# Straight-line gathers with fixed index columns, and visit codes in an SBUF table read at a runtime partition

## The chip, the cores and the metric

The kernel is one program on one core of a Trainium2 chip. The metric is the device time of one execution in microseconds (us). Engines are called PE (matmul; PEld is its weight load), DVE (vector), ACT (scalar), POOL (GpSimd) and SP (sync); a "q" behind the name means that engine's sequencer, which loads registers, branches, waits and issues.

## What is computed

A graph of 3125 nodes with 128 features and 100000 edges, sorted by their destination node `dst`. The reference, cut to what matters:

```
def gat_layer(h, src, dst, Ws, Wd, a_s, a_d, bias):        # 3 layers, relu between
    xs = (h @ Ws).reshape(N, 4, 32); xd = (h @ Wd).reshape(N, 4, 32)
    e  = leaky_relu(sum(xs * a_s)[src] + sum(xd * a_d)[dst], 0.2)
    ex = exp(e - segment_max(e, dst)[dst])
    alpha = ex / (segment_sum(ex, dst)[dst] + 1e-16)
    return segment_sum(xs[src] * alpha, dst) + bias

x = layernorm(x + gat(x))
# relation layer, 8 edge types
msg  = (x @ W[rel])[src] + bias_term[rel]
gate = sigmoid(sum(msg * gw[rel]) + gate_bias[rel])
x = layernorm(x + relu(segment_sum(msg * gate, dst) + x @ loop_weight))
```

## The kernel before, in words

**Groups, windows, visits.** The 100000 edges are cut into G = 196 groups of 512 (the last is padded). A group's 512 source rows are fetched from a table in HBM by four indirect DMAs of 128 rows each into one slot of a ring of 14 slots in SBUF. The nodes are cut into windows of 32. A *visit* is one pair (group, window) in which the group has edges; the program finds the pairs on the chip, since it has to work for any edge list. The number of visits is rounded up to a multiple of Q = 8. The inputs here have 293 visits, so 296 are run in each of the three attention layers and again in the relation layer.

**Visit codes.** Each visit is described by one integer: slot, group and window number. In the setup DVE computes the codes (lines 805 to 817) in blocks of 512, 4 per partition, from the running counts of visits per group; SP writes each block to `vis` in HBM (line 293), and DVE waits for the landing. In the visit loops each of PE, ACT and DVE reads the codes of the next visits from `vis` into its own registers (function `codes`, line 250; the load is line 252), since slots and windows are runtime addresses.

**Visit loops.** `visits(n, ...)` is the body of n visits. The first body has Q = 8 visits, then come one or two of 8, then the long loop with bodies of U = 16 visits, then a last one of 8: here 8 + 8 + 17 x 16 + 8. PE's long loop is line 600, ACT's 464, DVE's 967. A body begins with `codes`: PE reads 16 codes that begin 3 visits back, ACT 16 that begin one ahead, DVE 21 that begin 4 back. In a visit t, DVE adds the sums of visit t-4 into `acc` (863), compares destinations for t+1 (848), updates the running maximum (866, 887), makes the scores' mask for t+1 (854) and reduces the maximum (894). PE transposes the mask of t (549), multiplies the weights of t-3 with the gathered rows (561) and transposes the exponentials of t-2 (555). ACT copies the transposed weights (434), makes the relu of t+1 (422) and the exponentials of t (428, 429). The engines are coupled by semaphores only: `s_mask`, `s_sc`, `s_relu`, `s_max`, `s_p`, `s_pt`, `s_pc`, `s_sum`.

**Gathers.** POOL's `gather` (line 362) loops 14 times over the ring. Because the index column would be a runtime address inside the loop, each half iteration first copies 28 index columns into `idx_now` (368), waits for that copy (370), and then issues 7 groups x 4 indirect DMAs (375) with fixed columns of `idx_now`. Before each group it waits on `s_free` for its slot. SP follows: `landed(g)` waits for the four DMAs and tells DVE (301); `free(g-10)` waits until PE has done the last visit of group g-10 and frees the slot (303 to 306). The groups are so issued in order, at most 14 ahead of the freed ones.

**Around the loops.** A layer begins with a table of the layer's rows (PE 587, ACT 454, SP's DMAs `xtab<-stage`, line 322); POOL waits for the tables (`s_tab`) and in the first layer for the codes (`s_ready`). It ends when the last visit is added; then the result is normalised and transposed (921 to 988), and the next table is made. After the three layers come a layer norm, a table of 8 relation messages per node (`gtab`), and the relation layer: its gathers are the same function, its visits are plainer (PE 561 with `lmask`, DVE 1070 and 1076) and run in bodies of 8 (PE 665, DVE 1085); DVE reads 10 codes per body there and PE 8.

Of the kernel before, what the change touches and what calls it, by code (L numbers as in the profile page):

```python
# [6 lines left out]
I32 = mybir.dt.int32  # L20
# [5 lines left out]
P = 128  # L26
N = 3125
# [18 lines left out]
U = 2 * Q  # L46
# [13 lines left out]
HALF = RING // 2  # L60
# [5 lines left out]
VB = 512  # L66
VMAX = G * (N // W + 1) + 2 * VB
assert RING * ITS == G and LAG_ADD <= Q and PARTS * TP == NT and T0 * RW <= 512 and PAD_DST < NP and NWX >= NW


def build(nc, x, src, dst, et, Ws, Wd, att_s, att_d, gat_b, Wr, rel_b, gate_w, gate_b, loop_w, out):
    with ExitStack() as ctx:
        def sb(name, shape, dt=F32):
            return ctx.enter_context(nc.sbuf_tensor(name, shape, dt))
# [7 lines left out]
        vis = nc.dram_tensor("vis", (VMAX,), I32).ap()  # L82
# [12 lines left out]
        idx_now = sb("idx_now", [P, 2, HALF * J], I32)  # L95
# [32 lines left out]
        vcode = sb("vcode", [P, J], I32)  # L128
        vnum = sb("vnum", [P, J])
# [4 lines left out]
        ctl = sb("ctl", [1, 6], I32)  # L134
# [43 lines left out]
        s_code = sem("s_code")  # L178
        s_vis = sem("s_vis")
# [10 lines left out]
        s_idx = sem("s_idx")  # L190
# [46 lines left out]
        def counts(eng):  # L237

            eng.wait_ge(s_ctl, 1)
            n_visits = eng.value_load(ctl[0:1, 1:2], min_val=G, max_val=VMAX)  # L240
            tail = eng.value_load(ctl[0:1, 3:4], min_val=G - Q, max_val=VMAX - 2 * U)
            return n_visits, tail

        def bodies(eng):

            return (eng.value_load(ctl[0:1, 0:1], min_val=G // Q, max_val=VMAX // Q),
                    eng.value_load(ctl[0:1, 4:5], min_val=2, max_val=3),
                    eng.value_load(ctl[0:1, 5:6], min_val=(G // Q - 4) // 2, max_val=VMAX // U - 4))
# [25 lines left out]
        def _(sp):  # L274
# [13 lines left out]
            sp.wait_ge(s_ctl, 1)  # L288
            n_blocks = sp.value_load(ctl[0:1, 2:3], min_val=1, max_val=VMAX // VB)
            n_visits, _ = counts(sp)  # L290
# [51 lines left out]
        def _(pool):  # L342
# [6 lines left out]
            pool.iota(vnum[:], [[1, J]], base=0, channel_multiplier=J,  # L349
# [41 lines left out]
        def _(act):  # L391
# [11 lines left out]
            n_visits, tail = counts(act)  # L403
            _, n_lead, n_long = bodies(act)
# [45 lines left out]
            with act.Fori(0, L) as l:  # L450
# [8 lines left out]
                code = codes(act, ENG.Activation, 0, Q + 1)  # L459
# [7 lines left out]
                visits(Q, base + tail, codes(act, ENG.Activation, tail + 1, Q - 1), more=False)  # L467
# [37 lines left out]
        def _(pe):  # L505
# [34 lines left out]
            n_visits, tail = counts(pe)  # L540
            n_short, n_lead, n_long = bodies(pe)
# [36 lines left out]
            with pe.Fori(0, L) as l:  # L578
# [18 lines left out]
                visits(Q, base, codes(pe, ENG.PE, 0, Q - LAG_SUM), back=False)  # L597
# [524 lines left out]
```

## Time and profile before

| | |
|---|---|
| runs | 4613.94 us median of 3 (4611.2 to 4616.3) |
| profiled execution | span 4613.1 us from its first to its last instruction, 82769 instructions |
| time around that span | 0.8 us, median of the runs less span |
| POOL busy | 3145.6 us (68%), of it the gathers of line 375 2300.5 (x2352) and 761.4 (x784) |
| PE busy | 2705.6 us (59%) |
| DVE busy | 2471.2 us (54%) |
| ACT busy | 1878.1 us (41%) |
| DMA | 52 GB/s on average; the 16 engines' mean busy share is 0.2 |
| TensorE clock | mean granted share 0.779 |
| chain that ended last | issue 27%, POOL 23%, DVE 13%, PE 12%, DVEq 10%, ACTq 8% |

Busy times are of the engines proper: register loads, branches and waits of a sequencer are not in them, though the engine behind it may stand idle meanwhile ("issue"). In the 40 slices of the page the four gather stretches are seen as POOL's runs of 7s, parted by slices with 5, 4, 3 and 2: three attention layers and the relation layer.

### The profile page before, as it was taken

To read this page: it belongs to the slowest core of one execution; us is meant where nothing else is said; L and a number is where in the kernel's file an instruction comes from. 1 tells how busy PE (TensorE), PEld (TensorE's weight loads), DVE (VectorE), ACT (ScalarE), POOL (GpSimd) and SP (SyncE) were. 2 spreads that over 40 slices of the span, in tenths; PEclk is the share of its full clock that TensorE was granted. 3 is DMA by queue.
4 is the path that set the end of the run, shared out by engine and by line. 5 is a ranking of instruction groups with operands and counts; after the bars stand their busy time and mean duration, and the time that the engine had idled before them with its cause. 6 is when DMAs were issued, how large, how long until landed. Compare 5 with 4: busy or idle time off the path is not lost.

```text
span 4613.1 us, 82769 instructions
## 1 busy us (share of the span) xinstructions
PE 2705.6 (59%) x17143; PEld 2368.3 (51%) x17143; DVE 2471.2 (54%) x7319; ACT 1878.1 (41%) x3829; POOL 3145.6 (68%) x3276
## 2 busy tenths in 40 slices
PE   3666666666566666666656666666656454544444
PEld 2555555556455555555545555555544444444444
DVE  4566666666666556656666666666675222222224
ACT  1455555555455555555535555555554000000000
POOL 3777777775477777777367777777722777777774
PEclk7788888888788888888868888888877666666666
DMA  3222222221122222222122222222203111111111
GB/s 74 54 52 53 52 53 52 53 52 36 42 54 52 53 52 53 53 52 53 25 53 52 53 53 53 53 52 53 52 12 129 50 51 50 51 50 50 51 50 44
DMA packets 122027, 239.66 MB, mean 52 GB/s; under 512 B 51763, under 2 KB 66720, under 8 KB 121705
## 3 DMA queue, kind: packets, MB, share of 16 engines
q0 software_dynamic: 100352, 211.74, 19.6%
q1 hardware_dynamic: 18248, 22.62, 1.5%
q10 hardware_dynamic: 3104, 2.43, 0.2%
q14 instruction: 295, 2.41, 0.2%
q8 instruction: 28, 0.46, 0.0%
HBM read 216.77 MB, written 19.82 MB: 51 GB/s over the span
## 4 chain that ended last, share of the span: by engine, by line
issue 27%; POOL 23%; DVE 13%; PE 12%; DVEq 10%; ACTq 8%; DMA 3%; ACT 3%; SPq 1%; POOLq 0%
POOL ring L375 23%; ACTq L252 8%; PE bank L561 7%; DVEq L884 3%; DVE acc L863 3%; ACT pe_w L434 2%; PE bank L549 2%; PE bank L555 2%; DVE dist L848 2%; DMA ring<-gtab,idx_now 2%; DVE lmask L854 2%; DVEq L848 2%; DVE nmax L866 2%; DVE nmax_old L887 2%; DVEq L854 1%
## 5 line engine op out<-in xcount | busy, mean ns | idle before, releaser
L375 POOL DMA_INDIRECT ring<-xtab,idx_now x2352 | 2300.5, 978 | 763.2 <-issue 664.0
L561 PE MATMUL bank<-ring,pe_w 128*128 x7104 | 1123.5, 308 | 424.1 <-ACT pe_w L434 420.6
L561 PEld LDWEIGHTS bank<-ring,pe_w 128*128 128x128 f32 x7104 | 1001.9, 218 | 518.8 <-issue 518.2
L549 PE MATMUL bank<-ident,lmask 128*128 128x128 f32 x3552 | 639.1, 308 | 775.1 <-issue 435.2
L422 ACT ACTIVATE relu<-bank,ad 128x512 f32<-128x512 f32 x888 | 610.5, 688 | 901.1 <-PE bank L549 893.9
L375 POOL DMA_INDIRECT ring<-gtab,idx_now x784 | 761.4, 971 | 254.7 <-issue 215.8
L549 PEld LDWEIGHTS bank<-ident,lmask 128*128 128x128 f32 x3552 | 437.5, 155 | 925.9 <-DVE lmask L854 471.1
L894 DVE CUSTOM_DVE_ANT_0 nz<-bank,relu,nmax_old 128x512 f32<-128x512 f32 x888 | 662.3, 746 | 332.8 <-ACT relu L422 332.8
L561 PE MATMUL bank<-ring,lmask 128*128 x2368 | 502.9, 392 | 538.1 <-DVE lmask L1070 537.7
L561 PEld LDWEIGHTS bank<-ring,lmask 128*128 128x128 f32 x2368 | 456.4, 292 | 585.3 <-issue 581.3
L434 ACT COPY pe_w<-bank 128x512 f32<-128x512 f32 x888 | 513.0, 578 | 596.8 <-issue 393.7
L854 DVE TENSOR_TENSOR lmask<-ring,dist 128x512 f32<-128x512 f32 x888 | 615.5, 693 | 239.7 <-issue 239.7
L428 ACT ACTIVATE pt<-nz,nmax_new 128x512 f32<-128x512 f32 x888 | 632.2, 712 | 0.0
L555 PE MATMUL bank<-ident,pt 128*128 128x128 f32 x3552 | 582.6, 290 | 0.0
L863 DVE SCALAR_TENSOR_TENSOR acc<-acc,fade,bank 128x129 f32 x888 | 307.4, 346 | 437.3 <-issue 353.4
L555 PEld LDWEIGHTS bank<-ident,pt 128*128 128x128 f32 x3552 | 466.7, 153 | 0.0
L413 ACT COPY ring<-acc 32x640 f32<-32x640 f32 x40 | 29.5, 737 | 1046.8 <-DVE acc L1076 1040.3
L1070 DVE TENSOR_TENSOR lmask<-dst_e,node_no 128x512 f32 x296 | 205.2, 693 | 384.0 <-SPq L301 342.1
L848 DVE TENSOR_TENSOR dist<-dst_e,node_no 128x128 f32 x888 | 257.7, 290 | 65.7 <-issue 38.8
L1076 DVE TENSOR_TENSOR acc<-acc,bank 128x128 f32 x296 | 85.5, 289 | 366.6 <-issue 290.2
L429 ACT ACTIVATE fade<-nmax_old,nmax_new 128x1 f32<-128x1 f32 x888 | 251.0, 283 | 0.0
L360 POOL MEMSET acc<- 128x2580 f32 (+1 forms) x20 | 46.9, 2355 | 248.7 <-DVE ring L927 222.0
(129 smaller groups left out, 977.6 us busy)
## 6 DMA issues: line engine op xcount, KB each, us to landing
ring<-xtab,idx_now POOLq DMA_INDIRECT x2352
gtab<-ring SPq DMA_DIRECT2D x25, 512.0 KB, 2.6
ring<-gtab,idx_now POOLq DMA_INDIRECT x784
xtab<-stage SPq DMA_DIRECT2D x15, 332.5 KB, 3.8
out_dram<-x_nm SPq DMA_DIRECT2D x4, 384.0 KB
wr_sb<-in_L_gnn_W_dram ACTq DMA_DIRECT2D x1, 512.0 KB, 13.3
relb_bc<-in_L_gnn_bias_term_dram ACTq DMA_DIRECT2D x1, 512.0 KB, 14.1
gw_bc<-n_L_gnn_gate_weight_dram ACTq DMA_DIRECT2D x1, 512.0 KB, 11.9
```

Source lines behind the costliest of these rows:

```text
L252: _, got = nc.values_load_multi_w_load_instructions(vis[bass.ds(first, n)].rearrange("(a b) -> a b", a=1), engines=[kind], min_val=0, max_ ...
L375: pool.indirect_dma_start(ring[:, k, j, 0:width], None, table, bass.IndirectOffsetOnAxis(idx_now[:, half, at:at + 1], 0)).then_inc(s_row[k ...
L422: act.activation(relu4[:, b, :], ps_scores[b][:], ACT.Relu, bias=ad4[:, bass.ds(window_of(act, code), 1)], scale=4.0).then_inc(s_relu, 1)
L428: act.activation(pt[:, b, :], nz[:, b, :], ACT.Exp, bias=nmax_new[:, b:b + 1], scale=-1.0)
L434: act.copy(pe_w[:, b].rearrange("p j m -> p (j m)"), ps_w[b][:]).then_inc(s_pc, 1)
L549: last = pe.transpose(ps_scores[b][:, j * P:(j + 1) * P], lmask[:, b, j, :], ident[:])
L555: last = pe.transpose(ps_w[b][:, j * P:(j + 1) * P], pt[:, b, j * P:(j + 1) * P], ident[:])
L561: last = pe.matmul(ps_sum[b][:, 0:width], lhsT=weights[:, b, j, :], rhs=ring_flat[:, bass.ds(slot * (J * RW) + j * RW, width)], start=(j = ...
L848: dve.tensor_tensor(dist[:, b], d, n, ALU.not_equal)
L854: dve.tensor_tensor(lmask[:, b].rearrange("p j (h n) -> p j h n", h=H), rows.unsqueeze(3).to_broadcast([P, J, H, W]), dist[:, b].unsqueeze ...
L863: return dve.scalar_tensor_tensor(s, s, fade[:, k:k + 1], ps_sum[b][:, 0:AW], ALU.mult, ALU.add)
L894: dve.tensor_tensor_reduce(nz[:, b, :], ps_scores[b][:], relu4[:, b, :], -SLOPE / SHRINK, nmax_old[:, k:k + 1], ALU.add, ALU.min, nmax_new ...
```

## The change

1. `gather` is written out: all 196 groups x 4 indirect DMAs stand in the program as straight-line code with fixed columns of `idx_gat` or `idx_rel`. `idx_now`, its copies, the waits for them and the loop over the ring are gone. Each group still waits on `s_free`. The code stands twice, once inside the loop over the three layers and once for the relation layer.
2. The codes are kept in SBUF, in `vtab`: partition row p of page b holds 16 entries (`ROW_Q`), namely the codes of the 8 visits of body 128 b + p, with those of the 4 visits before and the 4 after them. The HBM buffer `vis`, SP's writes and DVE's wait for their landing are gone. A body reads its codes from one partition row at an offset fixed at build time, with the partition held in a register.
3. All visit loops have bodies of 8 visits; the bodies of 16 are gone, with the arithmetic on `ctl` that counted them and two of the register loads at the start. Here that is 37 bodies in each layer: a first, 35 in the loop, a last.
4. The table takes four column blocks of 4 entries, so the three wide DVE operations that make codes run four times for the one page that 37 bodies need. Each of them has 128 x 4 x 196 elements, as before.

```
+ROW_Q = 2 * Q
+PAGE = P * Q
+PAGES = (G * (N // W + 1) + Q + PAGE - 1) // PAGE
-        vis = nc.dram_tensor("vis", (VMAX,), I32).ap()
-        idx_now = sb("idx_now", [P, 2, HALF * J], I32)
-        vcode = sb("vcode", [P, J], I32)
-        vnum = sb("vnum", [P, J])
+        vtab = sb("vtab", [P, PAGES * ROW_Q], I32)
+        vnum = sb("vnum", [P, ROW_Q])
...
-        def codes(eng, kind, first, n):
+        def codes(eng, kind, body, first, n):
+            c = first + LAG_ADD
+            if isinstance(body, int):
+                row = vtab[body:body + 1, c:c + n]
+            else:
+                page = nc.s_assert_within(body >> (P.bit_length() - 1), 0, PAGES - 1, skip_runtime_bounds_check_because=MADE)
+                at = nc.s_assert_within(body & (P - 1), 0, P - 1, skip_runtime_bounds_check_because=MADE)
+                row = bass.at_runtime_partition(vtab[0:1, bass.ds(page * ROW_Q + c, n)], at)
             _, got = nc.values_load_multi_w_load_instructions(
-                vis[bass.ds(first, n)].rearrange("(a b) -> a b", a=1), engines=[kind], min_val=0,
+                row, engines=[kind], min_val=0,
...
-            with sp.Fori(0, n_blocks) as b:
-                sp.wait_ge(s_code, b + 1)
-                sp.dma_start(vis[bass.ds(b * VB, VB)].rearrange("(p q) -> p q", q=J), vcode[:]).then_inc(s_vis, 16)
...
             def gather(table, idx, width, l):
-                with pool.Fori(0, ITS) as it:
-                    for half in range(2):
-                        pool.wait_ge(s_free, l * G + it * RING + (half * HALF + 1))
-                        pool.tensor_copy(idx_now[:, half, :],
-                                         idx[:, bass.ds(it * (RING * J) + half * HALF * J, HALF * J)]).then_inc(s_idx, 1)
-                        pool.wait_ge(s_idx, (l * ITS + it) * 2 + half + 1)
-                        for k in range(half * HALF, (half + 1) * HALF):
-                            stand(pool, s_free, l * G + it * RING + (k + 1))
-                            for j in range(J):
-                                at = (k - half * HALF) * J + j
-                                pool.indirect_dma_start(
-                                    ring[:, k, j, 0:width], None, table,
-                                    bass.IndirectOffsetOnAxis(idx_now[:, half, at:at + 1], 0)).then_inc(s_row[k], 16)
+                for g in range(G):
+                    stand(pool, s_free, l * G + (g + 1))
+                    for j in range(J):
+                        pool.indirect_dma_start(
+                            ring[:, g % RING, j, 0:width], None, table,
+                            bass.IndirectOffsetOnAxis(idx[:, g * J + j:g * J + j + 1], 0)).then_inc(s_row[g % RING], 16)
...
-                with act.Fori(1, n_lead) as i:
-                    visits(Q, base + i * Q, codes(act, ENG.Activation, i * Q + 1, Q))
-                with act.Fori(0, n_long) as i:
-                    first = act.snap(n_lead * Q + i * U)
-                    visits(U, base + first, codes(act, ENG.Activation, first + 1, U))
+                with act.Fori(1, n_bodies - 1) as i:
+                    visits(Q, base + i * Q, codes(act, ENG.Activation, i, 1, Q))
...
-                with pe.Fori(1, n_lead) as i:
-                    visits(Q, base + i * Q, codes(pe, ENG.PE, i * Q - LAG_SUM, Q))
-                with pe.Fori(0, n_long) as i:
-                    first = pe.snap(n_lead * Q + i * U)
-                    visits(U, base + first, codes(pe, ENG.PE, first - LAG_SUM, U))
+                with pe.Fori(1, n_bodies - 1) as i:
+                    visits(Q, base + i * Q, codes(pe, ENG.PE, i, -LAG_SUM, Q))
...
+            with dve.Fori(0, n_pages) as b:
+                for q in range(0, ROW_Q, J):
+                    num = vnum[:, q:q + J]
+                    dve.tensor_tensor(vge, num.unsqueeze(2).to_broadcast([P, J, G]),
+                                      off.unsqueeze(1).to_broadcast([P, J, G]), ALU.is_ge)
+                    dve.drain()
+                    dve.tensor_tensor(vwt, vge, step_k.unsqueeze(1).to_broadcast([P, J, G]), ALU.mult)
+                    dve.drain()
+                    dve.tensor_reduce(vsum, vwt, AX, ALU.add)
+                    dve.drain()
+                    dve.tensor_tensor(vtab[:, bass.ds(b * ROW_Q + q, J)], vsum, num, ALU.add)
...
-                with dve.Fori(1, n_lead) as i:
-                    visits(Q, base + i * Q, codes(dve, ENG.DVE, i * Q - LAG_ADD, Q + LAG_ADD + 1), l)
-                with dve.Fori(0, n_long) as i:
-                    first = dve.snap(n_lead * Q + i * U)
-                    visits(U, base + first, codes(dve, ENG.DVE, first - LAG_ADD, U + LAG_ADD + 1), l)
+                with dve.Fori(1, n_bodies - 1) as i:
+                    visits(Q, base + i * Q, codes(dve, ENG.DVE, i, -LAG_ADD, Q + LAG_ADD + 1), l)
...
-            with dve.Fori(1, n_short) as i:
-                code = codes(dve, ENG.DVE, i * Q - LAG, Q + LAG)
+            with dve.Fori(1, n_bodies) as i:
+                code = codes(dve, ENG.DVE, i, -LAG, Q + LAG)
```

## Rows read from the trace of the kernel before

**Rows 1.** Groups by line on POOL, first layer's gathers (84 to 1115 us): busy, mean | idle.
```profile
L375 POOL DMA_INDIRECT ring<-xtab,idx_now x784 | 767.5, 979 | 254.4 <-issue 221.3 <-POOL idx_now L368 23.0 <-SPq L306 10.1
L368 POOL COPY idx_now<-idx_gat 128x28 int32 x28 | 8.9, 319 | 41.1 <-DMA xtab<-stage 41.1
```

**Rows 2.** The same for the relation layer's gathers (3540 to 4566 us).
```profile
L375 POOL DMA_INDIRECT ring<-gtab,idx_now x784 | 761.4, 971 | 254.7 <-issue 215.8 <-POOL idx_now L368 22.8 <-SPq L306 16.2
L368 POOL COPY idx_now<-idx_rel 128x28 int32 x28 | 7.8, 280 | 90.1 <-DMA gtab<-ring 89.9
```

**Rows 3.** Timeline of POOL: start us, duration us, what [idle before].
```profile
84.93 1.12 POOL L375 DMA_INDIRECT ring<-xtab,idx_now  x1 [0.92 <-POOL idx_now L368]
...
1113.68 0.94 POOL L375 DMA_INDIRECT ring<-xtab,idx_now  x1 [0.31 <-issue]
...
1212.68 0.98 POOL L375 DMA_INDIRECT ring<-xtab,idx_now  x1 [0.84 <-POOL idx_now L368]
...
2339.13 0.98 POOL L375 DMA_INDIRECT ring<-xtab,idx_now  x1 [0.84 <-POOL idx_now L368]
```

**Rows 4.** Line 894, first layer: duration ns min/median/max, first and last start us.
```profile
L894 DVE CUSTOM_DVE_ANT_0 nz<-bank,relu,nmax_old x296: 737/746/752, 98.2 to 1165.4; 128x512 f32<-128x512 f32 x148
```

**Rows 5.** Timeline of DVE and ACT around one body's end, columns as in rows 3.
```profile
1679.62 0.75 DVE L894 CUSTOM_DVE_ANT_0 nz<-bank,relu,nmax_old 128x512 f32<-128x512 f32 x1
...
1682.21 0.74 DVE L894 CUSTOM_DVE_ANT_0 nz<-bank,relu,nmax_old 128x512 f32<-128x512 f32 x1
...
1689.79 0.35 DVE L863 SCALAR_TENSOR_TENSOR acc<-acc,fade,bank 128x129 f32 x1 [6.82 <-issue]
...
1699.90 0.58 ACT L434 COPY pe_w<-bank 128x512 f32<-128x512 f32 x1 [7.28 <-issue]
```

**Rows 6.** Line 252, two bodies of 16 (1670 to 1762 us), columns as in rows 4.
```profile
L252 PEldq TENSOR_LOAD <-vis x2: 6923/7008/7092, 1682.6 to 1740.7; - x2
...
L252 DVEq TENSOR_LOAD <-vis_ptr x2: 1107/1114/1120, 1685.0 to 1743.1; - x2
...
L252 DVEq TENSOR_LOAD <-vis x2: 2885/2928/2970, 1686.5 to 1744.5; - x2
...
L252 ACTq TENSOR_LOAD <-vis x2: 6600/6666/6733, 1693.1 to 1750.9; - x2
```

**Rows 7.** Register loads of one value from SBUF (lines 304 and 241).
```profile
L304 SPq TENSOR_LOAD <-incl_i x784: 262/268/286, 142.5 to 4575.2; - x196
...
L241 DVEq TENSOR_LOAD <-ctl x1: 322/322/322, 59.8 to 59.8; - x1
```

**Rows 8.** Line 252 in a body of 8 visits (119 to 131 us).
```profile
L252 ACTq TENSOR_LOAD <-vis x1: 3448/3448/3448, 127.0 to 127.0; - x1
```

**Rows 9.** DVE's jump back: body of 16 (line 967), relation body of 8 (line 1085).
```profile
L967 DVEq COMPARE_BRANCH x1: 74/74/74, 1681.9 to 1681.9; - x1
L967 DVEq MOVE x1: 43/43/43, 1685.0 to 1685.0; - x1
...
L1085 DVEq COMPARE_BRANCH x1: 69/69/69, 3658.9 to 3658.9; - x1
L1085 DVEq MOVE x1: 36/36/36, 3659.2 to 3659.2; - x1
```

**Rows 10.** Chain of waits, end of the relation gathers: start us, us, what.
```profile
4563.45 4.09 DMA ring<-gtab,idx_now
```

**Rows 11.** Groups by line on DVE, setup (60 to 92 us), columns as in rows 1.
```profile
L821 DVE TENSOR_TENSOR pe_w<-wr_sb,gw_bc 128x1024 f32<-128x1024 f32 x1 | 1.2, 1226 | 3.3 <-DMA vis<-vcode 3.3
...
L806 DVE TENSOR_TENSOR nz<-vnum,ring 128x784 f32<-128x784 f32 x1 | 1.0, 977 | 0.2 <-issue 0.2
```

**Rows 12.** Timeline of PE after that body's end, columns as in rows 3.
```profile
1700.67 2.08 PE L561 MATMUL bank<-ring,pe_w 128*128 x8 [7.09 <-ACT pe_w L434]
...
1704.40 2.04 PE L561 MATMUL bank<-ring,pe_w 128*128 x8
```

**Rows 13.** Busy us (x instructions) of PE, PEld, DVE, ACT, POOL, granted clock, DMA.
```profile
2350.00:2380.00 30.00, 17.38 (x100) 14.73 (x101) 17.38 (x54) 14.16 (x29) 22.21 (x25) 0.73 0.23 53
```

More of the change, by code:

```diff
@@ L45 @@
 Q = 8
-U = 2 * Q
 PARTS = 5
@@ L65 @@
 FLOOR = 1e15
[L66 to L68 removed]
+ROW_Q = 2 * Q
+PAGE = P * Q
+PAGES = (G * (N // W + 1) + Q + PAGE - 1) // PAGE
+VMAX = PAGES * PAGE
+assert RING * ITS == G and LAG_ADD + Q + 1 <= ROW_Q and PARTS * TP == NT and T0 * RW <= 512 and PAD_DST < NP and NWX >= NW
 def build(nc, x, src, dst, et, Ws, Wd, att_s, att_d, gat_b, Wr, rel_b, gate_w, gate_b, loop_w, out):
@@ L402, in _ @@
             act.dma_start(loop_sb[:], loop_w).then_inc(s_w, 16)
-            n_visits, tail = counts(act)
-            _, n_lead, n_long = bodies(act)
+            n_bodies, n_visits, tail = counts(act)
             for s, n in ((s_p, LAG), (s_pc, LAG_SUM)):
@@ L458, in _ @@
                 base = l * n_visits
-                code = codes(act, ENG.Activation, 0, Q + 1)
+                code = codes(act, ENG.Activation, 0, 0, Q + 1)
                 relu(base + 1, 0, code[0])
                 visits(Q, base, code[1:], back=False)
-                with act.Fori(1, n_lead) as i:
-                    visits(Q, base + i * Q, codes(act, ENG.Activation, i * Q + 1, Q))
-                with act.Fori(0, n_long) as i:
-                    first = act.snap(n_lead * Q + i * U)
-                    visits(U, base + first, codes(act, ENG.Activation, first + 1, U))
-                visits(Q, base + tail, codes(act, ENG.Activation, tail + 1, Q - 1), more=False)
+                with act.Fori(1, n_bodies - 1) as i:
+                    visits(Q, base + i * Q, codes(act, ENG.Activation, i, 1, Q))
+                visits(Q, base + tail, codes(act, ENG.Activation, n_bodies - 1, 1, Q - 1), more=False)
                 for b in range(LAG):
@@ L539, in _ @@
                     last.then_inc(s_set, 1)
-            n_visits, tail = counts(pe)
-            n_short, n_lead, n_long = bodies(pe)
+            n_bodies, n_visits, tail = counts(pe)
             pe.sem_inc(s_pt, LAG + 1)
@@ L596, in _ @@
                 base = l * n_visits
-                visits(Q, base, codes(pe, ENG.PE, 0, Q - LAG_SUM), back=False)
-                with pe.Fori(1, n_lead) as i:
-                    visits(Q, base + i * Q, codes(pe, ENG.PE, i * Q - LAG_SUM, Q))
-                with pe.Fori(0, n_long) as i:
-                    first = pe.snap(n_lead * Q + i * U)
-                    visits(U, base + first, codes(pe, ENG.PE, first - LAG_SUM, U))
-                code = codes(pe, ENG.PE, tail - LAG_SUM, Q + LAG_SUM)
+                visits(Q, base, codes(pe, ENG.PE, 0, 0, Q - LAG_SUM), back=False)
+                with pe.Fori(1, n_bodies - 1) as i:
+                    visits(Q, base + i * Q, codes(pe, ENG.PE, i, -LAG_SUM, Q))
+                code = codes(pe, ENG.PE, n_bodies - 1, -LAG_SUM, Q + LAG_SUM)
                 visits(Q, base + tail, code[0:Q])
@@ L664, in _ @@
             pe.wait_ge(s_mu, NT)
-            with pe.Fori(0, n_short) as i:
-                code = codes(pe, ENG.PE, i * Q, Q)
+            with pe.Fori(0, n_bodies) as i:
+                code = codes(pe, ENG.PE, i, 0, Q)
                 for k in range(Q):
@@ L802, in _ @@
             dve.drain()
-            with dve.Fori(0, n_blocks) as b:
-                dve.tensor_tensor(vge, vnum[:].unsqueeze(2).to_broadcast([P, J, G]),
-                                  off.unsqueeze(1).to_broadcast([P, J, G]), ALU.is_ge)
-                dve.drain()
-                dve.tensor_tensor(vwt, vge, step_k.unsqueeze(1).to_broadcast([P, J, G]), ALU.mult)
-                dve.drain()
-                dve.tensor_reduce(vsum, vwt, AX, ALU.add)
-                dve.drain()
-                dve.tensor_tensor(vcode[:], vsum, vnum[:], ALU.add).then_inc(s_code, 1)
-                dve.drain()
-                dve.tensor_scalar(vnum[:], vnum[:], float(VB), None, ALU.add)
-                stand(dve, s_vis, b * 16 + 16)
+            with dve.Fori(0, n_pages) as b:
[9 more added lines that the diff above has]
+                    dve.tensor_tensor(vtab[:, bass.ds(b * ROW_Q + q, J)], vsum, num, ALU.add)
+                dve.drain()
+                dve.tensor_scalar(vnum[:], vnum[:], float(PAGE), None, ALU.add)
                 dve.drain()
@@ L959, in _ @@
                 base = l * n_visits
-                code = codes(dve, ENG.DVE, 0, Q + 1)
+                code = codes(dve, ENG.DVE, 0, 0, Q + 1)
                 mask_dist(0, code[0], l)
@@ L964, in _ @@
                 visits(Q, base, (None,) * LAG_ADD + tuple(code), l, back=False)
-                with dve.Fori(1, n_lead) as i:
-                    visits(Q, base + i * Q, codes(dve, ENG.DVE, i * Q - LAG_ADD, Q + LAG_ADD + 1), l)
-                with dve.Fori(0, n_long) as i:
-                    first = dve.snap(n_lead * Q + i * U)
-                    visits(U, base + first, codes(dve, ENG.DVE, first - LAG_ADD, U + LAG_ADD + 1), l)
-                code = codes(dve, ENG.DVE, tail - LAG_ADD, Q + LAG_ADD)
+                with dve.Fori(1, n_bodies - 1) as i:
+                    visits(Q, base + i * Q, codes(dve, ENG.DVE, i, -LAG_ADD, Q + LAG_ADD + 1), l)
+                code = codes(dve, ENG.DVE, n_bodies - 1, -LAG_ADD, Q + LAG_ADD)
                 visits(Q, base + tail, code, l, more=False)
@@ L1076, in add_plain @@
                 return dve.tensor_tensor(s, s, ps_sum[b][:, 0:D], ALU.add)
-            code = codes(dve, ENG.DVE, 0, Q)
+            code = codes(dve, ENG.DVE, 0, 0, Q)
             for k in range(Q):
@@ L1090, in _ @@
                     dve.drain()
-            code = codes(dve, ENG.DVE, tail + (Q - LAG), LAG)
+            code = codes(dve, ENG.DVE, n_bodies - 1, Q - LAG, LAG)
             for b in range(LAG):
```

44 lines of the change are left out of this document (12 added, 32 removed).

## The prediction, written before the changed kernel was built or run

> **What bounds the kernel now.** I read the page's chain of waits first: a quarter of it is POOL issuing gathers and another quarter "issue", idle time that no engine explains. Then POOL's groups over one layer. From the first layer's first gather to the end of its last, 84.9 to 1114.6 us, POOL is 767.5 us in the 784 DMAs and idle for 254.4, nearly all of it short gaps that follow every DMA; its waits for free slots are 10.1 us [rows 1, 3]. So POOL runs at almost its own pace, 1.3 us per DMA, 1029.7 us per layer. The visits take longer still: the last reduction of the layer starts at 1165.4, that is 1080.5 us after the first gather [rows 3, 4]. The ring's slack (up to ten groups) carries the difference, so that POOL is done 51 us before the visits. Two rates 5% apart therefore set a layer, and the visits' is the later one.
>
> Why are the visits slower? Inside a body one visit follows another in 2.59 us (line 894 to line 894) [rows 5]; PE's code loads in two successive bodies start 58.1 us apart [rows 6]. 16 x 2.59 = 41.4, so each end of a body costs 16.7 us. The rows show of what. PE reads 16 codes in 7.0 us; DVE's jump back takes 3.0 us, its pointer to `vis` 1.1 and its 21 codes 2.9 [rows 6, 9]: DVE is idle for 6.8 us [rows 5]. Only when PE has its codes can it make the scores, and with them ACT the last relu of its body; only then does ACT begin its own load of 6.7 us, and it stands for 7.3 us [rows 5, 6]. Two loads of 7 us lie in series, and the slow clock after them adds the rest: PE's next two visits are 3.73 us apart [rows 12].
>
> In the relation layer the gathers, again 784, have the same pace [rows 2], and DVE waits for them; its visits are lighter.
>
> **The change part by part.** All sums are against the profiled execution, 4613.1 us of span; the median of the runs is 4613.94, so 0.8 us lie around it.
>
> *Codes from SBUF, bodies of 8.* What does a register load from SBUF cost? The trace has it for one value only: 0.27 us on SP, 0.32 on DVE [rows 7]. From HBM, 16 codes that start at an odd place cost 0.44 us each on PE, 8 on ACT 0.43 each, but DVE's 21, which start at a multiple of four, 0.14 each [rows 6, 8]: loads from a good alignment take several values at a time. In a table row PE begins at entry 1, ACT at 5 (both odd) and DVE at 0. I take 8 x 0.27 = 2.2 us for PE and ACT (at most 3.5, the HBM price) and for DVE's 13 values 13 x 0.14 = 1.8 (at most 13 x 0.32 = 4.2). The pointer load of 1.1 us goes, since an SBUF address is known; some 0.3 us of register arithmetic for page and row comes. DVE's jump back costs 3.0 us in the body of 16 and 0.3 in the relation body of 8 [rows 9]; the new attention body lies between in length, and I take 0.3.
>
> DVE: jump 0.3 + arithmetic 0.6 + load 1.8, less 1.0 in which the last reduction still runs: 1.7 us of idle time. PE and ACT in series: 2.2 + 0.6 for PE, transposes and relu 1.4, 2.2 + 0.6 for ACT, together 7.0, of which two visits (5.2 us) pass anyhow, since ACT's first product is needed only in the next visit: 1.8 over. I take 2.5 us for an end of a body; with every upper price DVE's 3.0 + 0.6 + 4.2 - 1.0 makes 6.8. The visits then need 37 x (8 x 2.59 + 2.5) = 859 us of pure work, at most 37 x 27.5 = 1018, where they needed 1067 (98.2 to 1165.4).
>
> *What is late next: the gathers.* 859 is far below POOL's 1030, so the layer becomes gather-bound and the visits' gain is cut off there. This is the decisive step: of the roughly 200 us per layer which the codes give back, only what the gathers allow is seen.
>
> *Gathers written out.* The copies go: 8.9 us of them and 23.0 of waits for them, per layer, in place of which 28 ordinary gaps of 0.31 stand (8.7): 23.2 us less; in the relation layer 7.8 + 22.8 - 8.7 = 21.9 [rows 1, 2, 3]. The gap of 0.3 after every DMA is also there between DMAs of one group, with no wait and no branch between them, so I leave it. The DMA itself reads 128 indices from one column of either tile: same price. For the pace the bounds are 0.94 + 0.31 us per DMA (undisturbed), 980 us per layer, and today's 1029.7. SP's order and its waits for slots stay; with visits less than ten groups behind they are not felt.
>
> *A layer then:* gathers 1029.7 - 22.4 = 1007.3 (27 copies inside, the 28th ahead of the first). After the last DMA its landing is 4.1 - 0.9 = 3.2 us away [rows 10]; the visit of the last group follows about 1.6 visits later, 4.2; three padded visits after it (293 to 296), 7.8: 15.2. So 1022.5 us from the first gather to the last reduction against 1080.5: 58.0, and 0.8 for the copy ahead: 58.8 us per layer. The stretch from there to the next layer's first gather, 1165.4 to 1212.7 [rows 3, 4], has nothing of the change. Three layers: 176.4.
>
> *Relation layer.* It follows the gathers today and will after: 21.9. Its DVE and PE loads get cheaper, hidden behind the gathers, but for the last pointer load: 1.1. Its visits with 10 codes from an entry that is even but no multiple of four have time in hand.
>
> *Setup.* Two register loads fewer on each engine and a few one-element operations: 1 us earlier (0.6 to 3). The table adds nine wide operations of 0.98 us, some 9.5 with their drains, and drops the 3.3 us wait for the landing in HBM [rows 11]. Nothing on the path: POOL's first wait ends with the tables `xtab`, not with DVE [rows 1], and the delay of DVE's first visit by some 6 us is made up behind the gathers. Without that cover it costs 6 us once. SP loses one DMA ahead of the `xtab` writes; nothing.
>
> Sum: 176.4 + 21.9 + 1.1 + 1 = 200.4. Span 4412.7, with 0.8 around it 4413.5.
>
> One rule of the Trainium skill speaks against the change. The trace: DVE's jump over a body of 16 visits takes 3.0 us, over the small relation body 0.3 [rows 9]. The page "Runtime: NRT & Kernel Launch", section "Instruction fetch mechanics", says that engines stream instructions sequentially and that a taken branch to something outside the current two blocks stops the engine for a fetch. By this rule the jump may stay at 3.0 us on DVE, and there are twice as many; the visits would need 37 x (20.7 + 4.4) = 929 us, still below 1007, and the sum stays. The same section holds that straight-line code crosses its blocks mostly hidden, which would leave the written-out gathers at the sum above.
>
> **Rivals.**
>
> *A: straight-line code starves POOL.* A pass of some 1200 instructions is no longer a short loop, and each fetch could stop POOL as the jump stops DVE: 12 times 3.0 us if one in a hundred instructions did so, 36 us in each of four passes. 4413 + 144 = 4557. For it: 3.0 us is what a fetch costs when it isn't ahead [rows 9]. Against: POOL takes 1.3 us per DMA, so that a fetch has plenty of time to be ahead, and DVE shows nothing like it inside its long body.
>
> *B: the boundary stays dear, and comes twice as often.* If the loads from SBUF cost as much per value as the odd ones from HBM, DVE's 13 are 5.7 us; with its jump at 3.0 and arithmetic 0.6 less 1.0 that is 8.3 us per body of 8. The visits need 37 x 29.0 = 1073 us, 6 more than now, three times; the relation layer still gives 22. 4613 + 18 - 24 = 4607: no change to speak of. It starts to bind above 6.5 us per boundary. Against it: 0.27 to 0.32 us for a value [rows 7].
>
> *C, slower than before: the TensorE clock.* When the visits wait for gathers PE idles between them. In the gather-limited start of a layer the granted clock is 0.73, half of the time at 1.2 GHz [rows 13], and there two visits are 3.73 us apart [rows 12]. If PE stayed at the low clock through the layer, the visits would need 296 x 3.73 + 37 x 2.5 = 1197 us, 130 more than now: 4613 + 390 - 24 = 4979. It decides where more than 62% of the visits run at the low clock (5.6 us per body to be lost, 9.1 at most). For it: rows 13. Against: a PE that falls behind is busy without a pause, and after such a stretch today's clock rises again; 3.73 against 3.4 us per visit of gather time means that it would fall behind. So I expect bits of low clock that cost 5 to 10 us at a layer's end and no more.
>
> **How the numbers follow.** Gather-bound as forecast: 0.80. A 0.07, B 0.07, C 0.04; 0.02 for a POOL whose pace itself gets better, down to 980 us per layer (four times 27 less: 4305). The likeliest case's own range is 4375 to 4460: the pace of a DMA 1% off either way is 40 us, and the layers' ends 5 to 10 us each later. B in part and the clock in part reach up from there, so the range is 4355 to 4510, which leaves out A in full, C and the best pace. What a measurement of this kernel can tell from no change is about 0.2%, 9 us. Faster: the forecast, A and the pace, 0.89, and half of B, 0.92; same 0.03; slower 0.05.
>
> **What would show it.** Right: POOL's 784 gathers of a layer take 1000 to 1015 us with no `idx_now`; DVE and PE wait for landed groups (SP, line 301's successor) throughout the layers; the last reduction comes some 15 us after the last gather; DVE's idle time at a body's end is 2 to 3 us; loads of line 252's successor take 2.2 us or less on PE and ACT. Wrong: stretches of 3 us without a DMA on POOL (A); visits that end much later than the gathers with long loads (B) or with the granted clock near 0.5 (C); a gap after each DMA that is longer or shorter than 0.3.

## The result

The changed kernel takes 4347.63 us (median of 4, 4344.4 to 4349.3) against 4613.66 us beside it: a ratio of 0.9422, 95% interval 0.9408 to 0.9435. Forecast were 4413 us and a range of 4355 to 4510. The gain is 266 us, not 200: the direction and the mechanism came as forecast, the size of one term did not.

The page of the changed kernel (line numbers are its own: 345 is the indirect DMA, 236 the code load, 806 the mask operation and 846 the reduction of a visit):

```profile
span 4346.9 us, 83085 instructions
PE 2681.3 (62%) x17143; PEld 2330.3 (54%) x17144; DVE 2482.7 (57%) x7327; ACT 1889.5 (43%) x3830; POOL 3049.3 (70%) x3164
PEclk7999899998799999899879999999977555565556
...
POOL 64%; issue 23%; DMA 5%; DVE 3%; SPq 1%; PE 1%; DVEq 1%; ACT 1%; POOLq 0%; ACTq 0%
```

In the chain of waits POOL's share went from 23% to 64%, and DVE, PE and ACTq, 33% before, are down to 4%: the layers hang on the gathers now. POOL's groups over the first layer and the relation layer (busy, mean | idle), as in [rows 1, 2], and the reductions of the first layer (first and last start), as in [rows 4]:

```profile
L345 POOL DMA_INDIRECT ring<-xtab,idx_gat x784 | 752.5, 960 | 276.9 <-issue 251.0 <-SPq L285 25.9
...
L345 POOL DMA_INDIRECT ring<-gtab,idx_rel x784 | 742.3, 947 | 329.2 <-issue 220.5 <-DMA gtab<-ring 89.5 <-SPq L285 19.2
```
```profile
L846 DVE CUSTOM_DVE_ANT_0 nz<-bank,relu,nmax_old x296: 737/745/752, 101.3 to 1089.1; 128x512 f32<-128x512 f32 x148
```

The mean DMA has become shorter, 0.960 us for 0.979 and 0.947 for 0.971, with the same rows fetched. POOL's timeline around the end of the first layer, as in [rows 3] (start, duration, what [idle before]):

```profile
1071.68 0.94 POOL L345 DMA_INDIRECT ring<-xtab,idx_gat  x1 [0.30 <-issue]
1072.92 0.94 POOL L345 DMA_INDIRECT ring<-xtab,idx_gat  x1 [0.30 <-issue]
...
1135.14 0.95 POOL L345 DMA_INDIRECT ring<-xtab,idx_gat  x1 [10.23 <-DMA xtab<-stage]
```

The last gather of the layer ends at 1073.9 and the last reduction starts at 1089.1: 15.2 us later, where it was 50.8. Laid side by side, the stretches of the two executions account for the span's 266.2 us within rounding:

| stretch | before | after | gain |
|---|---|---|---|
| first gather begins at | 84.9 | 82.7 | 2.2 |
| gathers of the three attention layers, first start to last end | 1029.7, 1028.8, 1027.6 | 991.1, 992.3, 988.9 | 113.8 |
| last gather's end to last reduction, three times | 50.8, 50.5, 47.8 | 15.2, 15.1, 14.8 | 104.0 |
| last reduction to next first gather, three times | 47.3, 47.2, 126.8 | 46.0, 45.9, 124.9 | 4.5 |
| gathers of the relation layer | 1023.0 | 982.0 | 41.0 |
| from there to the end | 48.7 | 47.8 | 0.9 |

The code loads and the end of a body, as in [rows 5, 6]: line 236 between 540 and 560 us (duration ns, start us), then DVE's timeline.

```profile
L236 PEldq TENSOR_LOAD <-vtab x1: 1988/1988/1988, 549.6 to 549.6; - x1
...
L236 DVEq TENSOR_LOAD <-vtab x1: 1120/1120/1120, 551.1 to 551.1; - x1
...
L236 ACTq TENSOR_LOAD <-vtab x1: 1813/1813/1813, 553.3 to 553.3; - x1
```
```profile
551.38 0.08 DVE L846 DVE_READ_ACCUMULATOR2_ANT nmax_new<- 128x1 f32 x1
552.61 0.35 DVE L815 SCALAR_TENSOR_TENSOR acc<-acc,fade,bank 128x129 f32 x1 [1.15 <-issue]
```

DVE stands for 1.15 us where it stood for 6.8 [rows 5].

### The profile page after: what moved, and what is told of

It reads as the page before. It is cut to its first block, busy times and chain, and to the rows that moved or that the text cites. A ratio compares the mean times of both kernels' runs of the same rounds, so it can differ in the third digit from the quotient of the medians.

```text
span 4346.9 us, 83085 instructions
## 1 busy us (share of the span) xinstructions
PE 2681.3 (62%) x17143; PEld 2330.3 (54%) x17144; DVE 2482.7 (57%) x7327; ACT 1889.5 (43%) x3830; POOL 3049.3 (70%) x3164
## 4 chain that ended last, share of the span: by engine, by line
POOL 64%; issue 23%; DMA 5%; DVE 3%; SPq 1%; PE 1%; DVEq 1%; ACT 1%; POOLq 0%; ACTq 0%
POOL ring L345 64%; DMA ring<-xtab,idx_gat 3%; DMA ring<-gtab,idx_rel 1%; DVE h_fm L937 1%; SPq L283 1%; ACT ring L461 1%; PE bank L552 0%; DMA ring<-in_edge_type_dram 0%; POOLq L216 0%; DVEq L894 0%; PE bank L526 0%; SPq L269 0%; DMA xtab<-stage 0%; DVE ring L879 0%; PE bank L599 0%
## 5 line engine op out<-in xcount | busy, mean ns | idle before, releaser
L345 POOL DMA_INDIRECT ring<-xtab,idx_gat x2352 | 2256.5, 959 | 774.4 <-issue 689.8
L526 PE MATMUL bank<-ring,pe_w 128*128 x7104 | 1068.5, 298 | 72.2 <-ACT pe_w L403 68.6
L526 PEld LDWEIGHTS bank<-ring,pe_w 128*128 128x128 f32 x7104 | 957.1, 209 | 143.0 <-issue 140.4
L514 PEld LDWEIGHTS bank<-ident,lmask 128*128 128x128 f32 x3552 | 421.2, 152 | 1135.4 <-DVE lmask L806 1050.9
L345 POOL DMA_INDIRECT ring<-gtab,idx_rel x784 | 742.3, 947 | 329.2 <-issue 220.5
L526 PE MATMUL bank<-ring,lmask 128*128 x2368 | 532.1, 407 | 467.6 <-DVE lmask L1019 467.6
L526 PEld LDWEIGHTS bank<-ring,lmask 128*128 128x128 f32 x2368 | 478.8, 306 | 521.6 <-issue 521.4
L382 ACT COPY ring<-acc 32x640 f32<-32x640 f32 x40 | 29.5, 737 | 1004.2 <-DVE acc L1025 997.8
L839 DVE COPY nmax_old<-nmax 128x1 f32 x888 | 136.5, 154 | 153.0 <-issue 153.0
## 6 DMA issues: line engine op xcount, KB each, us to landing
relb_bc<-in_L_gnn_bias_term_dram ACTq DMA_DIRECT2D x1, 512.0 KB, 14.8
```

The source lines that it names most:

```text
L345: pool.indirect_dma_start(ring[:, g % RING, j, 0:width], None, table, bass.IndirectOffsetOnAxis(idx[:, g * J + j:g * J + j + 1], 0)).then_ ...
L514: last = pe.transpose(ps_scores[b][:, j * P:(j + 1) * P], lmask[:, b, j, :], ident[:])
L526: last = pe.matmul(ps_sum[b][:, 0:width], lhsT=weights[:, b, j, :], rhs=ring_flat[:, bass.ds(slot * (J * RW) + j * RW, width)], start=(j = ...
```

## The experiments

**1. Which of the two parts brings the gain? The gathers alone.** The kernel before with `gather` as in the change, all else as it was:

```
-                with pool.Fori(0, ITS) as it:
-                    ... idx_now copies, waits, DMAs from idx_now ...
+                for g in range(G):
+                    stand(pool, s_free, l * G + (g + 1))
+                    ... DMAs from idx[:, g * J + j:g * J + j + 1] ...
```

> The kernel before with the written-out gathers alone; codes stay in HBM, bodies of 16. Theory (the visits set an attention layer before the change): the three attention layers keep their length, last reduction about 1080 us after the first gather, and POOL now waits for free slots; only the relation layer gets shorter, by the 22 us of its copies to at most 41. Total 4575 to 4592. Rival (the gathers' own pace set the layers and the codes did little): 23 to 38 us per layer come off, 4460 to 4520. For the length of a DMA: if the copies and the loop were what made some DMAs longer than 0.94 us, their mean falls to 0.95 to 0.96 here; if it was how VectorE's operations fall against POOL's, it stays near 0.97 in the attention layers.

Measured: 4589.9 us, ratio 0.9943 (0.9927 to 0.996). Reductions of the first layer, and POOL's groups there and in the relation layer:

```profile
L885 DVE CUSTOM_DVE_ANT_0 nz<-bank,relu,nmax_old x296: 739/745/752, 97.6 to 1163.6; 128x512 f32<-128x512 f32 x148
```
```profile
L366 POOL DMA_INDIRECT ring<-xtab,idx_gat x784 | 773.2, 986 | 292.4 <-issue 271.3 <-SPq L306 21.1
L366 POOL DMA_INDIRECT ring<-gtab,idx_rel x784 | 761.3, 971 | 330.1 <-issue 232.8 <-DMA gtab<-ring 90.3 <-SPq L306 7.0
```

97.6 to 1163.6 is the kernel before again: the visits set an attention layer. Of the copies' 22 us some 11 go into waiting for slots (21.1 us for 10.1), 6 into longer DMAs, and by the rest POOL is done earlier, 56.2 us ahead of the last reduction and not 50.8. Only the relation layer is shorter, its gathers taking 1001.1 us for 1023.0. The DMAs did not get shorter by being written out: 0.986 and 0.971 us.

**2. The codes alone.** The changed kernel with the gathers put back into their loop with `idx_now`.

> The changed kernel with the gathers back in their loop with idx_now; codes from SBUF, bodies of 8. Theory: gather-bound all the same, each layer's last reduction 15 us after its last gather, and the gathers about 23 us longer per layer than in the changed kernel for their copies (1010 to 1020), provided that the shorter DMAs come from the visits' new timing: total 4347 + 4 x 23 = 4435 to 4450. Rival (the shorter DMAs come from the written-out code): mean DMA 0.975, gathers 1030 us again, 4490 to 4505.

Measured: 4446.0 us, ratio 0.9633 (0.9616 to 0.9649). POOL's groups over the second layer, then its DMAs over the relation layer:

```profile
L357 POOL DMA_INDIRECT ring<-xtab,idx_now x784 | 750.8, 958 | 254.8 <-issue 225.5 <-POOL idx_now L350 22.9 <-SPq L288 6.4
L350 POOL COPY idx_now<-idx_gat 128x28 int32 x27 | 8.5, 314 | 0.1
```
```profile
L357 POOL DMA_INDIRECT ring<-gtab,idx_now x784 | 748.8, 955 | 254.7 <-issue 225.8 <-POOL idx_now L350 22.8 <-SPq L288 6.1
```

The copies cost what they did, the DMAs are short (0.958): so in the attention layers the shorter DMAs come with the codes, and not with the straight-line code. In the relation layer the codes alone bring 0.971 down to 0.955, the written-out gathers alone leave it at 0.971, and only the two together reach 0.947. The two parts give 28 and 172 us alone and 266 together; the written-out gathers are worth 28 us while the visits set the layers and about 95 once the gathers do.

**3. Bodies of 8 with the codes still in HBM.** In the kernel before, the long loops of PE, ACT and DVE are removed:

```
-                with dve.Fori(1, n_lead) as i:
-                    visits(Q, base + i * Q, codes(dve, ENG.DVE, i * Q - LAG_ADD, Q + LAG_ADD + 1), l)
-                with dve.Fori(0, n_long) as i:
-                    ...
+                with dve.Fori(1, n_short - 1) as i:
+                    visits(Q, base + i * Q, codes(dve, ENG.DVE, i * Q - LAG_ADD, Q + LAG_ADD + 1), l)
```

> The kernel before with bodies of 8 only; codes still in HBM, gathers still in their loop. The one end between two bodies of 8 in the trace of before took 29.5 us for 8 visits, so the visits need 37 x 29.5 = 1092 us where they needed 1067: 25 us more per attention layer, 4690 in all (4660 to 4710). Theory: body size alone costs, the place of the codes gives. Rival (the shorter body is itself a gain, as VectorE's jump of 3.0 us goes): at or under 4613.

Measured: 4649.3 us against 4617.6 beside it, ratio 1.0065 (1.0048 to 1.0082): slower by 0.65%, but below the expected 4660 to 4710. The reductions of its first layer:

```profile
L888 DVE CUSTOM_DVE_ANT_0 nz<-bank,relu,nmax_old x296: 739/745/752, 98.4 to 1181.2; 128x512 f32<-128x512 f32 x148
```

8 visits take 29.4 us there, and 29.5 were read off beforehand. Between the first and the last reduction there are 36 ends of bodies and 295 steps, not the 37 and 296 of the expectation; that is most of the difference between its 25 us more per layer and the 16 in this row. An end costs 8.7 us with codes from HBM, and 16.7 with twice the visits: body size alone is nearly neutral, the place of the codes is not.

**4. The visits' own pace.** The changed kernel with two of the four DMAs of each group left out, so half of the rows stay unfetched; their places in the ring are cleared once a layer.

```
-                    for j in range(J):
+                    for j in range(0, J, 2):
```

> The changed kernel with two of each group's four DMAs left out (half of the rows stay unfetched; those places are cleared once a layer), so that POOL needs 2.5 us per group instead of 5. If the attention layers are gather-bound after the change, the visits now run at their own pace: 37 x (20.7 + 1.5 to 2.5) = 820 to 860 us from the first to the last reduction instead of 991, the layers 130 to 165 us shorter each, the relation layer some 350 to 450 shorter: total 3400 to 3620. Rival (the visits set the layers after the change too): they stay within 20 us of 991.

Measured: 3473.9 us. Reductions of the first layer:

```profile
L848 DVE CUSTOM_DVE_ANT_0 nz<-bank,relu,nmax_old x296: 742/745/752, 99.0 to 928.6; 128x512 f32<-128x512 f32 x148
```

With the gathers out of the way the visits take 829.6 us where they take 987.8 in the changed kernel: 22.5 us for 8 of them, so an end of a body costs 1.8 us. The changed kernel's layers are gather-bound by about 160 us each. The mean granted clock of the whole run is 0.936 here.

**What makes a DMA longer?** In the kernel before, 168 to 175 of the 784 DMAs of an attention layer last 1.0 us or more, the rest 0.94; in the changed one 57 to 69; in the relation layer 71 and 12. The timeline of before, second layer:

```profile
1270.10 0.94 POOL L375 DMA_INDIRECT ring<-xtab,idx_now  x1 [0.30 <-issue]
...
1270.88 0.69 DVE L854 TENSOR_TENSOR lmask<-ring,dist 128x512 f32<-128x512 f32 x1 [0.23 <-issue]
...
1271.35 1.04 POOL L375 DMA_INDIRECT ring<-xtab,idx_now  x1 [0.30 <-issue]
...
1272.69 0.94 POOL L375 DMA_INDIRECT ring<-xtab,idx_now  x1 [0.30 <-issue]
...
1273.48 0.69 DVE L854 TENSOR_TENSOR lmask<-ring,dist 128x512 f32<-128x512 f32 x1 [0.23 <-issue]
...
1273.94 1.04 POOL L375 DMA_INDIRECT ring<-xtab,idx_now  x1 [0.30 <-issue]
```

The mask operation of 1270.88 runs until 1271.57, over the start of the DMA of 1271.35, and that DMA ends at 1272.39, 0.82 us after it. The DMA of 1272.69 meets no mask at its start and takes 0.94. This holds throughout: of the second layer's DMAs, 175 start with a mask operation running for at least another 0.13 us; they last 1.09 us on average and end, in the median, 0.817 us after the mask does. The other 609 average 0.945. In the changed kernel's second layer 65 start so and average 1.15. Priced against 0.945 the masks cost that layer 25 us before and 13.5 after, and that is all but 1 us of the 12.4 by which its DMAs shrank. Of the operations that run at a start, the mask has two operands in SBUF. The reduction of line 894 has one in SBUF and one in PSUM: in the three attention layers of before 256 DMAs start with at least 0.13 us of it to go, none lasts 1.0 us, and their mean is 0.944.

The Trainium skill has a rule for it: the page "SBUF — State Buffer", section "Who interferes with whom", says that a VectorE instruction with two inputs in SBUF contends with a GpSimd instruction that reads SBUF, because its second input comes through a read interface that the two share, and that the order of issue decides which of them blocks. The DMAs that end 0.82 us after a mask agree. The same section of the Trainium skill reports a probe in which `tensor_tensor` did not stall a DMA; for the indirect DMAs here the measured 1.09 us against 0.945 decides. What the DMA reads as it starts, the index column being the candidate, no record shows.

**5. The mask's second operand in PSUM.** The changed kernel with

```
-        dist = sb("dist", [P, 2, J, W])
+        dist = ps[6][:, 0:2 * J * W].rearrange("p (b j n) -> p b j n", b=2, j=J)
```

> The changed kernel with dist, the second operand of VectorE's mask operation (128x512), held in a PSUM bank instead of SBUF. Theory (a gather DMA that starts while VectorE runs an operation with two SBUF operands waits for its end): the 74 DMAs per attention layer that last 1.0 us or more nearly vanish, the mean goes from 0.960 to 0.945 us, the gathers of a layer from 991 to 979 or 981 us; three layers give 30 to 36 us: 4311 to 4320. Rival (any busy VectorE slows the DMAs, or the length has another source): mean 0.96, 4347 as before.

Measured: 4324.6 us, ratio to before 0.9355 (0.9343 to 0.9368; the changed kernel has 0.9422, 0.9408 to 0.9435): it is faster than both. POOL's group over the second layer, and a DMA that starts while a mask runs:

```profile
L345 POOL DMA_INDIRECT ring<-xtab,idx_gat x784 | 742.3, 947 | 249.2 <-issue 207.3 <-SPq L285 31.4 <-DMA xtab<-stage 10.4
```
```profile
1190.39 0.69 DVE L806 TENSOR_TENSOR lmask<-ring,bank 128x512 f32<-128x512 f32 x1 [0.24 <-issue]
1190.76 0.95 POOL L345 DMA_INDIRECT ring<-xtab,idx_gat  x1 [0.30 <-SPq L285]
```

In that layer 50 DMAs start with a mask running for at least another 0.13 us, and they average 0.946 us. Six of 784 are still over 1.0, each over an operation of line 800 (0.29 us, two SBUF operands). The gathers take 981.1 us for 992.3, as expected; the total lies just above the expected 4311 to 4320. (The long DMAs that the expectation puts at 74 per layer are 57 to 69.) By the ratios the step from the changed kernel is some 30 us; its median of 4324.6 stands against runs of before that are 7 us higher than in the first comparison.

**6. The same edit in the kernel before.**

> The same edit in the kernel before. Theory: the mean DMA of an attention layer goes from 0.979 to about 0.945 us, but the visits set these layers, so nothing comes of it: last reduction 1080 us after the first gather, 4608 to 4620; the relation layer is not touched by the edit and keeps 0.971. Rival (the gathers' pace sets the layers of before): 27 us less per layer, 4533.

Measured: 4619.7 us, ratio 0.9996 (0.9986 to 1.0005). First layer, POOL and the reductions:

```profile
L375 POOL DMA_INDIRECT ring<-xtab,idx_now x784 | 747.5, 954 | 269.1 <-issue 219.2 <-SPq L306 27.0 <-POOL idx_now L368 23.0
```
```profile
L894 DVE CUSTOM_DVE_ANT_0 nz<-bank,relu,nmax_old x296: 743/745/752, 98.5 to 1162.7; 128x512 f32<-128x512 f32 x148
```

20 us of DMA time per layer gone and nothing gained, as the visits were the bound. The mean is 0.954 and not the expected 0.945, and the 180 long DMAs that are left in the three layers show why: 179 of them start under line 848's operation, as here.

```profile
377.95 0.29 DVE L848 TENSOR_TENSOR bank<-dst_e,node_no 128x128 f32 x1
...
378.02 1.03 POOL L375 DMA_INDIRECT ring<-xtab,idx_now  x1 [0.30 <-issue]
```

Its result now goes to PSUM, but its two inputs still lie in SBUF. Over the three attention layers 227 DMAs start with at least 0.13 us of it to go and average 1.026 us; 406 start so under the mask, now with one input in PSUM and its result in SBUF, and average 0.945. It is the inputs that count here, not where the result goes.

**7 to 9. Masks moved against the DMAs.** Only in the relation layer, which is gather-bound with slack on VectorE. A copy from PSUM to scratch stands ahead of the mask (7), behind it (8), and ahead of it with a second copy of 192 columns (9):

```
+                dve.tensor_copy(relu4[:, 0, :], ps[0][:])
+                dve.tensor_copy(relu4[:, 1, 0:192], ps[1][:, 0:192])   # 9 only
                 dve.tensor_tensor(lmask[:, b]..., d, n, ALU.is_equal)
```

> The changed kernel; in each relation visit VectorE first copies a 128x512 tile from PSUM to a scratch tile (0.69 us), then makes its mask. The mask operation, which begins 0.3 us after a DMA's start most often, then begins about 0.25 us ahead of the next DMA's start and is still running there. Theory: many DMAs last until 0.82 us after the mask's end, their mean rises from 0.947 to 1.00 or 1.07, and the relation gathers from 982 to 1020 or 1080 us; total 4385 to 4445. Rival (VectorE's operations don't hold the gathers): 4347 to 4352.

> Control to the delay: the same added copy behind the mask operation instead of ahead of it, so as much VectorE work, but the first mask of a group keeps its place against the DMAs. Theory: only masks of second visits move; mean DMA of the relation layer 0.947 to 0.97, total 4347 to 4365. Rival (more VectorE work as such slows the gathers): as much as with the delay ahead.

> The changed kernel; in each relation visit VectorE first copies 128x512 and then 128x192 values from PSUM to scratch, then makes its mask. With the shorter copy alone the masks began 0.6 to 0.8 us after a DMA's start and so ended just as the next began; the second copy of about 0.3 us should bring them to 0.95 to 1.15, still running when the next DMA starts. Theory (a DMA lasts until 0.82 us after the end of the mask that runs at its start, and else 0.945): a group's first masks, 196 of them, make their DMA last 1.2 to 1.3 us; mean of the relation layer 1.00 to 1.04, its gathers 1025 to 1060 us; total 4385 to 4425. Rival (the length grows with VectorE's work and not with where it falls): the step from no copy to one copy was 0.012 us in the mean and 10 us in the gathers, so half as much again: 0.965 and 997 us, total 4366.

Measured: 4361.0, 4375.9 and 4398.0 us, ratios to the kernel before 0.9436, 0.9468 and 0.9541. POOL over the relation layer in 7, then 8, then 9:

```profile
L345 POOL DMA_INDIRECT ring<-gtab,idx_rel x784 | 752.0, 959 | 330.6 <-issue 216.7 <-DMA gtab<-ring 90.7 <-SPq L285 23.2
```
```profile
L345 POOL DMA_INDIRECT ring<-gtab,idx_rel x784 | 761.7, 972 | 329.7 <-issue 216.7 <-DMA gtab<-ring 89.8 <-SPq L285 23.2
```
```profile
L345 POOL DMA_INDIRECT ring<-gtab,idx_rel x784 | 788.8, 1006 | 330.2 <-issue 223.3 <-DMA gtab<-ring 90.4 <-SPq L285 16.5
```

7 and 8 missed their expectations: 7 was to take 4385 us or more and 8 at most 4365, though 8's mean of 0.972 came as expected. In 7 more than half of the masks (166 of 296) began 0.6 to 0.8 us after a DMA's start and ended just as the next began, so the delay cost little (60 long DMAs). I had added the copy's whole length to the mask's start, but the mask follows the copy without the gap of 0.25 us that stands ahead of it otherwise. In 8 the control was no control: more masks fell onto a start (53 long DMAs, 40 of them of 1.25 us or more); that these are the second visits' masks, pushed there by the copy, is my reading. Placed by what 7 had shown, 9 came as expected: 187 DMAs start under a mask, last 1.21 us on average and end 0.817 us after it, the other 597 keep 0.944, and the gathers grow to 1028.6 us.

The rival, length by the amount of VectorE's work, fails three times. 7 and 8 add the same work, and their relation gathers take 991.8 and 1001.5 us. 9 adds half as much again as 7, and its gathers take 37 us more, where the rival had 5. And the added work does nothing where it falls onto a start: in 8, 189 DMAs start with at least 0.13 us of the copy from PSUM to go, and they average 0.946 us, as this one:

```profile
3338.78 0.69 DVE L1021 COPY relu<-bank 128x512 f32<-128x512 f32 x1
...
3339.07 0.95 POOL L345 DMA_INDIRECT ring<-gtab,idx_rel  x1 [0.30 <-issue]
```

## Why the prediction was right or wrong

- *The visits set a layer before, the gathers after.* Right: experiments 1, 4 and 6.
- *Price of a body's end.* I took 2.5 us, measured 1.8. Loads from SBUF cost 1.99 us on PE and 1.81 on ACT (2.2 taken) and 1.12 on DVE for 13 values (1.8 taken). The arithmetic ahead of a load was announced as 0.3 us and summed as 0.6. All of it is hidden behind the gathers.
- *DVE's jump.* 0.31 us over the new body, as taken: none of its 105 jumps there takes more than 0.37 us. The profile's DMA queue for instructions has 295 packets before and 35 in experiment 3, which fits a target that is still at hand at the short body's end and was not at that of 16 visits; the record does not show it more directly. The refetch after a taken branch, of which the Trainium skill tells on the page "Runtime: NRT & Kernel Launch", section "Instruction fetch mechanics", did not show in the short body: 0.31 us for 3.0.
- *The end of a layer.* 15.2 us from the last gather to the last reduction forecast, 15.2, 15.1 and 14.8 measured: 104 us of the gain, 107 forecast. The parts were 0.4 us off each and made up for each other: in the first layer the last of the 293 visits reduces 7.8 us after the last gather (3.2 + 4.2 forecast), the three padded ones take 7.4 (7.8 forecast).
- *The copies.* 22.4 us per layer and 21.9 in the relation layer forecast. Where one half of an iteration followed another, POOL's gap was 1.09 to 1.14 us on average and is 0.31 now: 27 times the difference is 21.3 to 22.6 us per layer, and 21.5 in the relation layer. Right.
- *The pace of a DMA: the step that failed.* "For the pace the bounds are 0.94 + 0.31 us per DMA (undisturbed), 980 us per layer, and today's 1029.7" had the room in it, but the sum kept today's mean of 0.979. It fell to 0.960, 0.961 and 0.957, and in the relation layer from 0.971 to 0.947: 784 times the differences is 14.9 + 12.4 + 16.7 + 19.1 = 63 us of the 66 that were missed. The long DMAs stood in the trace of before; I took them for a property of the gathers instead of asking what runs beside them. Before, visits followed each other every 2.59 us and DMAs every 1.25, nearly half of that. In the rows of 1270 to 1274 us a DMA of 1.04 and one of 0.94 make, with their gaps, the same 2.59 us, so that once a mask lay over a start the next ones did too, for a whole run of visits. After, a visit waits for its group's landing, which follows POOL's own clock: most masks begin after a DMA's start and are over before the next. In the relation layer the cheaper loads may keep VectorE from falling behind at each body's end, with the same effect; there 84 DMAs started under a mask before and 23 do now. That the timing of the visits is the cause in the attention layers, and not the written-out code, is shown by experiments 1 and 2; in the relation layer two thirds of the shortening come with the codes alone and the rest only with both. That masks over starts are the mechanism is shown by 5, 6 and 9. Why the masks fall where they do against the DMAs is argued from the timeline, not shown.
- *The range.* I gave the better pace 0.02 and placed it at 980 us in all four passes, outside the range. The gathers came some 60% of the way from 1007 to 980 us in the attention layers and nearly all of the way in the relation layer. The 1% that I allowed the pace either way came from no row.
- *Rivals.* A (straight-line code starves POOL) fell: in the changed kernel no gap between two DMAs of an attention layer is longer than 0.31 us. B (a dear boundary) fell with the loads. C (the clock) fell: the granted clock is 0.91 between 300 and 1070 us, above the 0.85 of before. That this comes from PE's lost pauses of 7 us is likely, not shown. The 3.73 us that C takes for a visit in the gather-limited start of a layer stand in [rows 12], behind the end of a body in mid-layer.
- *Setup.* 2.2 us earlier, 1 forecast. The remaining 4.5 us lie between the last reduction and the next first gather, a place I had called untouched but for the 0.8 us of the first copy in each.

## What to carry to other kernels

Where two rates are close, work out both, and take the slower one's floor as the new bound: the gain of the codes was cut off by the gathers, and the gathers' gain (28 us alone, about 95 on top of the codes) was worth something only behind the codes. When an engine becomes the bound, ask also what made its instructions longer than their shortest: a mean of 0.979 with most at 0.944 is not a price but a collision, and a change in timing can end it. A control that adds work behind an operation moves what comes after it; where phases matter, read where things landed before calling it a control.

## What the runs showed of the hardware

- An indirect DMA on GpSimd that starts while VectorE runs a `tensor_tensor` with both inputs in SBUF, with 0.13 us or more of it to go, ends 0.817 us after it (0.944 us long otherwise). With one input in PSUM there is no effect (0.946), and with both in SBUF and the result in PSUM there still is one (1.026).
- A register load of several values goes by alignment. From SBUF, 13 values from a multiple of four take 1.12 us on DVE (0.09 each), and 8 values from an odd place 1.81 to 1.99 on ACT and PE (0.23 to 0.25 each). That it is not the engine shows in the relation layer, where DVE reads 10 values from an even place that is no multiple of four (0.23 each) and PE 8 from a multiple of four (0.08 each). From HBM it is 0.14 and 0.43 to 0.44 each [rows 6, 8], and 1.1 us ahead of it for the pointer.

```profile
L236 DVEq TENSOR_LOAD <-vtab x1: 2300/2300/2300, 3351.2 to 3351.2; - x1
...
L236 PEldq TENSOR_LOAD <-vtab x1: 601/601/601, 3352.1 to 3352.1; - x1
```

- A jump back costs DVE 3.0 us over its body of 16 visits [rows 9] and 0.31 over one of 8.
